# Multiplying one output projection into the next attention's query, key and value weights, on chip

**Profile.** The page is one execution under the profiler, slowest core; times in us unless marked ns, Lnnn a source line. Parts: engine busy times, 40 slices in busy tenths (PEclk is TensorE's granted clock), DMA queues, the critical chain, the costliest instruction groups (busy, mean ns, idle before and its releaser), DMA issues. The chain is left out here.

```text
span 4335.6 us, 105204 instructions
## 1 busy us (share of the span) xinstructions
PE 3831.1 (88%) x33858; PEld 2873.9 (66%) x33868; DVE 3024.0 (70%) x5614; ACT 2559.3 (59%) x4629; POOL 936.6 (22%) x1363
## 2 busy tenths in 40 slices
PE   6569989999999996999699989989999997885995
PEld 2257767777777774777466666666666665663784
DVE  8823279899899993222688878878888886676324
ACT  2422168788788882222577777767777775443231
POOL 2400000000000000000444444444445441000245
PEclk9789989999999998999799999999999998997997
DMA  1255465546456433333899999999999996433469
GB/s 71 87 180 181 148 171 148 144 132 162 123 148 158 129 97 132 128 134 113 270 322 322 330 295 327 324 325 295 331 328 326 323 329 210 132 122 124 144 212 334
DMA packets 381725, 900.52 MB, mean 208 GB/s; under 512 B 68738, under 2 KB 138114, under 8 KB 381058
## 3 DMA queue, kind: packets, MB, share of 16 engines
q1 hardware_dynamic: 310242, 601.76, 42.9%
q0 software_dynamic: 69216, 288.93, 21.7%
q10 hardware_dynamic: 1728, 3.15, 0.2%
HBM read 503.99 MB, written 389.60 MB: 206 GB/s over the span
## 5 line engine op out<-in xcount | busy, mean ns | idle before, releaser
L1147 DVE CUSTOM_DVE_ANT_0 ab_scores<-ab_scores,ab_added 128x1024 f32<-128x1024 f32 x512 | 630.0, 1231 | 269.3 <-PE ab_scores L1227 224.4
L617 DVE CUSTOM_DVE_ANT_0 aa_scores<-aa_scores,aa_added 128x1024 f32<-128x1024 f32 x512 | 628.8, 1228 | 104.0 <-PE aa_scores L680 100.3
L584 ACT ACTIVATE aa_prob<-aa_scores,aa_negmax 128x1024 f32<-128x1024 f32 x512 | 570.8, 1115 | 144.4 <-DVE aa_negmax L617 137.3
L1084 ACT ACTIVATE ab_prob<-ab_scores,ab_negmax 128x1024 f32<-128x1024 f32 x512 | 570.8, 1115 | 119.3 <-DVE ab_negmax L1147 110.1
L1207 PE MATMUL ab_bank<-ab_ident,ab_prob 128*128 128x128 f32 x4096 | 624.5, 276 | 11.1 <-DVE ab_u_sb L1134 2.4
L1207 PEld LDWEIGHTS ab_bank<-ab_ident,ab_prob 128*128 128x128 f32 x4096 | 502.6, 141 | 132.5 <-DVE ab_u_sb L1134 33.3
L1215 PE MATMUL ab_bank<-ab_r,ab_q 128*128 128x384 f32 (+2 forms) x1152 | 520.7, 461 | 78.0 <-DVE ab_r L1116 22.5
L691 PE MATMUL aa_bank<-aa_ident,aa_prob 128*128 128x128 f32 x4096 | 535.9, 274 | 0.8 <-DVE aa_probT L634 0.8
L691 PEld LDWEIGHTS aa_bank<-aa_ident,aa_prob 128*128 128x128 f32 x4096 | 482.3, 141 | 72.3 <-issue 2.0
L932 POOL DMA_DIRECT2D ab_added<-position_scores x512 | 274.4, 536 | 719.2 <-DMA position_scores<-ab_u_sb 563.3
L680 PE MATMUL aa_scores<-aa_k,aa_q 128*128 128x512 f32 x1024 | 373.9, 446 | 38.0 <-issue 14.9
(11 more groups left out here) (269 smaller groups left out, 6381.7 us busy)
## 6 DMA issues: line engine op xcount, KB each, us to landing
position_scores<-ab_u_sb SPq DMA_DIRECT2D x512, 132.0 KB, 5.6
aa_added<-prior_bias SPq DMA_DIRECT2D x128, 512.0 KB, 3.8
ab_added<-position_scores POOLq DMA_DIRECT2D x128, 512.0 KB, 7.9
position_scores<-ab_u_sb SPq DMA_DIRECT2D x512, 116.0 KB, 4.7
ab_added<-position_scores POOLq DMA_DIRECT2D x128, 448.0 KB, 5.9
position_scores<-ab_u_sb SPq DMA_DIRECT2D x512, 100.0 KB, 4.2
ab_added<-position_scores POOLq DMA_DIRECT2D x128, 384.0 KB, 5.5
position_scores<-ab_u_sb SPq DMA_DIRECT2D x512, 84.0 KB, 3.7
```

What stands on the lines that cost most here:

```text
L584: act.activation(prob[u % NP][:, :], scores[u % 2][:, :], ACT.Exp, bias=negmax[:, u % 4:u % 4 + 1], scale=-1.0, accum_out=den[:, tt % 2, h ...
L617: dve.tensor_tensor_reduce(out=dst[:, :], in0=dst[:, :], in1=added[tt % NADD][:, :], scale=-SCALE, scalar=3e38, op0=ALU.add, op1=ALU.min, ...
L1084: act.activation(prob[u % NP][:, :], scores[u % 2][:, :], ACT.Exp, bias=negmax[:, u % 4:u % 4 + 1], scale=-1.0, accum_out=den[:, tt % 2, h ...
L1147: dve.tensor_tensor_reduce(out=dst[:, :], in0=dst[:, :], in1=added[u % NADD][:, :], scale=-SCALE, scalar=3e38, op0=ALU.add, op1=ALU.min, a ...
```

**Starting point.**

- time, median of 3 runs: 4336.5 us (4332.41 to 4348.3)
- profiled execution: its own time, its span: 4337.25 us, 4335.6 us
- TensorE (PE) busy: 3831.1 us, 88%
- VectorE (DVE) busy: 3024.0 us, 70%
- ScalarE (ACT) busy: 2559.3 us, 59%
- GpSimd (POOL) busy: 936.6 us, 22%
- granted TensorE clock, mean: 0.949 of full speed

**Computes.**

```python
def cond(x, ...):                                   # first attention
    Q, K, V = x @ Wq.T + bq, x @ Wk.T + bk, x @ Wv.T + bv
    ...                                             # softmax with a prior: heads -> out
    return out @ Wo.T + bo                          # first output projection
def attn(c, ...):                                   # second attention, relative positions
    Q, K, V = c @ Wq.T + bq, c @ Wk.T + bk, c @ Wv.T + bv
    ...
    return out @ Wo.T + bo
x = x + attn(cond(x))
x = x + ffn(cond2(x))                               # adapter, then 8 experts, top 2
```

**Modification.** A new block, `folded_projection_block`, takes the place of `projection_block` for pb; pa keeps the old one. Before its loop it turns the output weight on TensorE, splits it, multiplies it into each of the three weights (48 matmuls of three products each), splits the products as they leave PSUM, and multiplies the output bias into three bias vectors with float32 matmuls. The loop has the stages q, k and v, which read x_hi and x_lo directly; the bias of v is added as v is evicted. Lines that only allocate, and the parts of the loop that stay as they were, are left out.

```diff
--- before.py
+++ after.py
...
+def folded_projection_block(nc, io, tag, source, weights, biases, q_d, k_d, v_d):
...
+    stages = ["q", "k", "v"]
...
+        NBANK = 4
+        bank = [m.ps(f"bank{i}", [P, CH]) for i in range(NBANK)]
+        turned = [m.ps(f"turned{i}", [P, D]) for i in range(2)]
+        shift_cols, shift_row = m.ps("shift_cols", [P, 2, KT]), m.ps("shift_row", [P, D])
...
+        groups = [(n, j) for n in stages for j in range(4)]
+        body = [(s, n, j) for s in range(2) for n, j in groups]
+        GT = len(body)
+        with_hi = [g for g, (_, n, _) in enumerate(body) if n != "v"]
+        NHI = len(with_hi)
+        bias_col = {"q": 0, "k": 1}
...
+            def _(sp):
+                sp.dma_start(ident[:, :], io["ident"]).then_inc(ident_loaded, 16)
+                for n, src in enumerate([wo_d] + [w_d[name] for name in stages]):
+                    if n == 2:
+                        sp.wait_ge(wo_turned, KT)
+                        sp.sem_inc(passed)
+                    if n == 3:
+                        sp.wait_ge(in_lo_done, 1)
+                        sp.sem_inc(passed)
+                        sp.wait_ge(shifted, 1)
+                        sp.sem_inc(passed)
+                    sp.dma_start(w_in[n % 2][:, :, :], src.rearrange("(k p) n -> p k n", p=P))\
+                        .then_inc(w_loaded[n % 2], 16)
+                    if n == 0:
+                        for c, col in enumerate(biases):
+                            sp.dma_start(cols[:, c, :], col).then_inc(cols_loaded, 16)
...
+            def _(act):
+                for c in range(KT):
+                    act.wait_ge(wo_turned, c + 1)
+                    act.activation(wo_hi[:, c, :], turned[c % 2][:, :], ACT.Identity).then_inc(wo_hi_done, 1)
+                def split_weight(n):
+                    i = (n + 1) % 2
+                    act.wait_ge(w_loaded[i], 16 * ((n + 1) // 2 + 1))
+                    if n >= 2:
+                        act.wait_ge(fold_done, KT * (n - 1))
+                    act.activation(in_hi[n % 2][:, :, :], w_in[i][:, :, :], ACT.Identity).then_inc(in_hi_done, 1)
+                split_weight(0)
+                for n, name in enumerate(stages):
+                    if n + 1 < len(stages):
+                        split_weight(n + 1)
+                    for j in range(KT):
+                        act.wait_ge(fold_done, KT * n + j + 1)
+                        act.activation(w_hi[name][:, j, :], bank[(KT * n + j) % NBANK][:, :], ACT.Identity)\
+                            .then_inc(fold_hi_done, 1)
+                act.wait_ge(cols_loaded, 16 * len(biases))
+                def split(b, s):
+                    act.wait_ge(x_loaded[s], b * 16 + 16)
+                    act.wait_ge(chunk_done[s], b + ONE)
+                    for k in range(KT):
+                        act.activation(x_hi[s][:, k, :], x_in[s][:, k, :], ACT.Identity,
+                                       bias=cols[:, 0, k:k + 1]).then_inc(x_hi_done, 1)
+                act.wait_ge(shift_taken, 2)
+                with act.Fori(0, B) as b:
+                    split(b, 0)
+                    for g, (s, name, j) in enumerate(body):
+                        if g == GT // 4:
+                            split(b, 1)
+                        if name == "v":
+                            continue
+                        act.wait_ge(stored[g % NST], b * (32 * GT // NST) + (32 * (g // NST) + ONE))
+                        act.wait_ge(group_done, b * GT + (g + 1))
+                        act.activation(st_hi[g % NST][:, :], bank[g % NBANK][:, :], ACT.Identity,
+                                       bias=folded[:, bias_col[name], j:j + 1]).then_inc(hi_done, 1)
+            @block.vector
+            def _(dve):
+                dve.wait_ge(cols_loaded, 16 * len(biases))
+                dve.tensor_copy(shift[:, :, :], cols[:, 1, :].rearrange("p (k a) -> p k a", a=1)
+                                .to_broadcast([P, KT, P])).then_inc(shift_ready, 1)
+                for c in range(KT):
+                    dve.wait_ge(wo_hi_done, c + 1)
+                    dve.tensor_tensor(wo_lo[:, c, :], turned[c % 2][:, :], wo_hi[:, c, :].bitcast(F32), ALU.subtract)\
+                        .then_inc(wo_lo_done, 1)
+                def split_weight(n):
+                    dve.wait_ge(in_hi_done, n + 1)
+                    dve.tensor_tensor(in_lo[n % 2][:, :, :], w_in[(n + 1) % 2][:, :, :],
+                                      in_hi[n % 2][:, :, :].bitcast(F32), ALU.subtract).then_inc(in_lo_done, 1)
+                split_weight(0)
+                for n, name in enumerate(stages):
+                    if n + 1 < len(stages):
+                        split_weight(n + 1)
+                    for j in range(KT):
+                        f = KT * n + j
+                        dve.wait_ge(fold_hi_done, f + 1)
+                        dve.tensor_tensor(w_lo[name][:, j, :], bank[f % NBANK][:, :],
+                                          w_hi[name][:, j, :].bitcast(F32), ALU.subtract).then_inc(fold_free, 1)
+                dve.wait_ge(shifted, len(stages))
+                dve.tensor_tensor(folded[:, :, :], shift_cols[:, :, :], cols[:, 2:4, :], ALU.add)\
+                    .then_inc(shift_taken, 1)
+                dve.tensor_copy(v_row[:, :], shift_row[:, :]).then_inc(shift_taken, 1)
+                dve.wait_ge(shift_taken, 2)
+                dve.sem_inc(bank_free, NBANK)
+                def split(b, s):
+                    dve.wait_ge(x_hi_done, b * (2 * KT) + (s + 1) * KT)
+                    for k in range(KT):
+                        ins = dve.scalar_tensor_tensor(out=x_lo[s][:, k, :], in0=x_in[s][:, k, :],
+                                                       scalar=cols[:, 0, k:k + 1],
+                                                       in1=x_hi[s][:, k, :].bitcast(F32),
+                                                       op0=ALU.add, op1=ALU.subtract)
+                    ins.then_inc(x_lo_done[s], 1)
+                with dve.Fori(0, B) as b:
+                    split(b, 0)
+                    for g, (s, name, j) in enumerate(body):
+                        if g == GT // 4:
+                            split(b, 1)
+                        src = bank[g % NBANK][:, :]
+                        if name == "v":
+                            dve.wait_ge(stored[g % NST], b * (32 * GT // NST) + (32 * (g // NST) + ONE))
+                            dve.wait_ge(group_done, b * GT + (g + 1))
+                            dve.tensor_tensor(st_v[g % NST][:, :], src, v_row[:, :], ALU.add).then_inc(bank_free, 1)
...
+                        dve.wait_ge(hi_done, b * NHI + (with_hi.index(g) + 1))
+                        dve.scalar_tensor_tensor(out=st_lo[g % NST][:, :], in0=src,
+                                                 scalar=folded[:, bias_col[name], j:j + 1],
+                                                 in1=st_hi[g % NST][:, :].bitcast(F32), op0=ALU.add, op1=ALU.subtract)\
+                            .then_inc(bank_free, 1)
+            @block.tensor
+            def _(pe):
+                pe.wait_ge(ident_loaded, 16)
+                pe.wait_ge(w_loaded[0], 16)
+                for c in range(KT):
+                    if c >= 2:
+                        pe.wait_ge(wo_lo_done, c - 1)
+                    for k in range(KT):
+                        last = pe.transpose(turned[c % 2][:, k * P:(k + 1) * P], w_in[0][:, k, c * P:(c + 1) * P],
+                                            ident[:, :])
+                    last.then_inc(wo_turned, 1)
+                def fold_bias(n, name):
+                    raw = w_in[(n + 1) % 2]
+                    pe.wait_ge(w_loaded[(n + 1) % 2], 16 * ((n + 1) // 2 + 1))
+                    if name == "v":
+                        for k in range(KT):
+                            last = pe.matmul(shift_row[:, :], shift[:, k, :], raw[:, k, :],
+                                             start=(k == 0), stop=(k == KT - 1))
+                    else:
+                        for j in range(KT):
+                            for k in range(KT):
+                                last = pe.matmul(shift_cols[:, n, j:j + 1], raw[:, k, j * P:(j + 1) * P],
+                                                 cols[:, 1, k:k + 1], start=(k == 0), stop=(k == KT - 1))
+                    last.then_inc(shifted, 1)
+                def fold(n, name):
+                    pe.wait_ge(in_lo_done, n + 1)
+                    for j in range(KT):
+                        f = KT * n + j
+                        if f >= NBANK:
+                            pe.wait_ge(fold_free, f - NBANK + 1)
+                        last = None
+                        for k in range(KT):
+                            for wa, xa in ((wo_hi, in_hi[n % 2]), (wo_hi, in_lo[n % 2]), (wo_lo, in_hi[n % 2])):
+                                first = last is None
```

(132 more changed lines are left out.)

**Predicted.** TensorE was taken to bound the kernel where the change acts. The loop loses 98 us and the work ahead of it costs 42 us, so 56 us saved: 4336.5 - 56 = about 4281 us, range 4264 to 4302.

**Effect.** Faster: a run takes 1.3% less time than it did.

The kernel with the change takes 4279.1 us (median of 4 runs, 4273.53 to 4285.82) against 4340.26 us (4 runs, 4332.41 to 4348.3) before. The ratio is 0.9866, with a 95% interval from 0.9852 to 0.988: 58 us saved, 52 to 64 by the interval. Its profiled execution took 4285.82 us, with a span of 4284.1 us.

A forecast was written before the change was run, and what follows sets the result against it.

The forecast's parts named there:

- The loop loses 98 us: Loop of pb: becomes pa's loop, a quarter fewer matmuls and no 13.1 us wait on c_lo, about 98 us less.
- The fold is fully exposed, 144 matmuls for 36 us: Ahead of pb's loop: 144 fold matmuls at 0.25 us cost 36 us, none hidden, since TensorE has nothing else there.
- The output weight lands at 1652.8 us as before: Start of block pb: the output weight's load was claimed to land at 1652.8 us, unchanged from the kernel before.
- Turning, splitting and the first bias product take 10 us: Before the fold matmuls: turning the output weight, splitting it and the query weight, and first bias product, some 10 us.
- The later bias products 8 us: Ahead of pb's loop: the two later bias products, counted as 20 float32 matmuls at 0.4 us, an estimated 8 us.
- the tail 7.3 us: Just ahead of pb's loop: last split and bias 2 us, then the split of x, 2.54 and 2.74 us.
- The loop's start: Start of pb's loop: claimed near 1714 us, about 42 us later than 1672.7 us, from the work ahead of it.
- The strongest way to slower, half clock through the whole fold: Fold at half clock adds 36 us, bias products cost 40 us, not 8; time about 4349 us; slower given 0.02.
- Behind the loop nothing changes: After pb's loop: nothing changes, and block ab only starts earlier by the amount saved, 56 us.

**Why the prediction was right, and which two of its steps missed.**

The forecast was 4281 us, within 4264 to 4302; measured were 4279.1 us. The main cause of the outcome is that a quarter of the second projection loop is gone: 384 of 1536 matmuls at 0.228 us, 87.6 us, and with them 11.8 us in which the q, k and v stages waited for the output projection of their chunk. The fold that replaces it delays the loop by 39.2 us.

**The loop loses 98 us.** Measured 99.4 us (386.1 to 286.7 us). The step rested on the first projection block of the same kernel, which already had the loop that the second one would get, 287 us for 1152 matmuls. The chip confirmed its parts: with the four stages kept but q, k and v freed of the output stage, the loop lost 11.8 us, where the waits of TensorE had shown 13.1 us, and the kernel took 4324.6 us, 13 us less than before; with the output projection left out, and so a loop of three stages with nothing folded ahead of it, the loop took 286.9 us, and the kernel 4227.06 us.

**The fold is fully exposed, 144 matmuls for 36 us.** Measured 36.0 us for the three folds, and with one product in place of three the loop started 22.2 us sooner for 96 matmuls fewer. The step that nothing hides it held. That the size fits to the tenth is partly chance: the price of 0.25 us held the stalls of the first projection loop, while the fold ran 132 matmuls at about 0.23 us and twelve at 0.43 us.

**The output weight lands at 1652.8 us as before.** This step failed. The block also starts 1.3 us earlier here, so the place in the block is what counts: the weight was there 6.3 us after the block's first load, not 12.7. It is issued second, ahead of the bias loads and of two loads of heads (1 MB each, issued by GpSimd), where it used to be issued fifth, behind them; with the four bias loads put back ahead of it, it took 13.1 us again. An issue order in the diff was read past.

**Turning, splitting and the first bias product take 10 us.** This step failed as well, the other way: 15.0 us from the output weight to the first fold matmul. It was summed from the lengths of the splits, as if the query weight were already there, and had no term for that load. The query weight landed near 1653.3 us, 8 us behind the output weight and 14.4 us after the block's first load; TensorE waited for it with the turn done, and only then made the first bias product, 6.96 us at half clock, since its 16 float32 matmuls are 32 instructions in the trace. TensorE also stood for 3.4 us within the turn, because VectorE first waited for biases that were now queued behind the weight, but that was over before the query weight came.

Both misses come from the one change of order. With the four bias loads put first again the output weight was there after 13.1 us and the fold began 10.9 us later, close to the 12.7 and 10 us of the forecast; the loop started only 2.6 us later than in the kernel after, though the output weight had moved by 6.8 us, because in the kernel after it is the query weight, and not the output weight, that sets the start. In the kernel after the two errors, 6.3 us too late and 5.0 us too short, nearly cancel. That is luck in the sum and not accuracy in the parts: the load that did set the start, and that the forecast does not have, landed 14.4 us after the first load, near the 12.7 us that it gave to another.

**The later bias products 8 us, the tail 7.3 us.** Measured 6.5 us between the folds and 7.8 us from the last fold matmul to the loop. The price of 0.4 us for each of 20 float32 matmuls fits neither product, and the sum is near by luck: the 16 of the key weight took 3.5 us, 0.22 us each, the four of the value weight 3.0 us, 0.76 us each. The loop's start was forecast 42 us later than before and was 39.2 us later.

**The strongest way to slower, half clock through the whole fold.** It did not come about. Windows of the kernel after over the transposes, the first 12 fold matmuls, the rest of the fold, the idle time ahead of the loop and the loop's first matmuls (window, length, busy time and instructions of TensorE, its weight loads, VectorE, ScalarE and GpSimd, granted clock, DMA share, GB/s):

```profile
1645.20:1660.20 15.00, 10.67 (x48) 9.93 (x49) 5.57 (x7) 6.21 (x6) 0.00 (x0) 0.50 0.69 249
1660.20:1665.50 5.30, 5.30 (x13) 4.17 (x14) 2.02 (x1) 0.00 (x0) 0.00 (x0) 0.50 0.55 198
1665.50:1702.80 37.30, 37.22 (x173) 29.71 (x171) 9.90 (x12) 8.42 (x13) 0.00 (x0) 1.00 0.00 0
1702.80:1710.50 7.70, 0.00 (x0) 0.00 (x0) 4.10 (x7) 3.11 (x5) 0.00 (x0) 0.74 0.00 0
1710.50:1715.00 4.50, 4.47 (x14) 3.60 (x15) 0.00 (x0) 0.12 (x1) 0.75 (x1) 0.68 0.50 162
```

The clock stands at 0.50, which is 1.2 GHz, through the turn and the first twelve fold matmuls (about 0.43 us from start to start), and at 1.00, 2.4 GHz, for the remaining 132 (about 0.23 us). Two neighbours from either stretch, in the timeline of the kernel after (start, modelled duration):

```profile
1661.69 0.63 PE L644 MATMUL pb_bank<-pb_in_hi,pb_wo_hi 128*128 128x512 f32 x1
...
1662.12 0.63 PE L644 MATMUL pb_bank<-pb_in_lo,pb_wo_hi 128*128 128x512 f32 x1
...
1666.24 0.39 PE L644 MATMUL pb_bank<-pb_in_hi,pb_wo_hi 128*128 128x512 f32 x1
...
1666.46 0.39 PE L644 MATMUL pb_bank<-pb_in_lo,pb_wo_hi 128*128 128x512 f32 x1
```

Only 12 x 0.2 = 2.4 us were lost to it in the fold, and 3.3 us in the first bias product (6.8 us from its start to the fold, where the same product for the key weight took 3.5 us). It falls in the 7.7 us in which TensorE does nothing ahead of the loop, so the loop starts at half clock again, as it did before the change. The Trainium skill, in "TensorE: Matmul & The Clock Gate", Part 1, knows the same two levels and puts a matmul of 512 columns at 426.7 ns at the lower and 215.7 ns at the upper; the trace agrees at the lower (0.43 us) and is a little slower at the upper (0.22 to 0.23 us).

**Behind the loop nothing changes.** Held within the spread, with a caution for whoever compares two spans. The second attention took 1539.1 us in the profiled execution before and 1548.7 us after, and in the experiments 1535.0 to 1547.2 us, with the same instructions and DMA engines at 0.96 to 0.97. By two single executions the change would seem worth 51.5 us; the block that it touches shows 60.2 us, and the runs 58 us (52 to 64), which leaves room for a lasting effect of a few us on the blocks behind.

**What to carry to other kernels.**

Where a change turns one block into the shape that another block of the same kernel has, that other block's length is the best price for it, stalls included. Work moved ahead of a loop costs its full length if the bounding engine has nothing else to do there, so it is priced by matmuls at that engine's pace and then by the chain of loads and splits in front of it. That chain is read from the order of the issues in the code, each load with all that is issued ahead of it, and up to the last load that the work needs: bringing one load forward gains only until the next one binds. Two errors of 5 us in it can hide each other.

**What the runs showed of the hardware.**

A small load came late behind a large one. The four bias loads of 2 KB, with the time from issue to landing as the last column, issued behind the 1 MB weight in the kernel after:

```profile
pb_cols<-in_abv SPq DMA_DIRECT2D x1, 2.0 KB, 4.9
...
pb_cols<-in_bbk SPq DMA_DIRECT2D x1, 2.0 KB, 8.3
```

and the same two issued ahead of it, with the biases put first:

```profile
pb_cols<-in_abv SPq DMA_DIRECT2D x1, 2.0 KB, 1.7
...
pb_cols<-in_bbk SPq DMA_DIRECT2D x1, 2.0 KB, 4.2
```

The last one took 8.3 us behind the weight and 4.2 us ahead of it, issued 0.34 us after the first load of heads; in the kernel before, issued 0.13 us ahead of the heads, it took 1.7 us. The Trainium skill, in "DMA: Bandwidth & Descriptors", section "Queues, rings and completion order", says that descriptors are consumed in ring order and that an engine takes turns between the queues that have work; the trace agrees, with the small loads late behind a large one of their own queue, and the weight at 5.9 us when issued 1.07 us ahead of the heads on the other queue and at 10.8 us when issued 0.82 us behind them.

A float32 matmul stands in the trace as two instructions: the 16 matmuls of a bias product for q or k are 32 instructions of one column, 6.96 us at the lower clock and 3.5 us at the upper. Each of them comes with a load of 128x128 weights, and in the first product these loads are busy for 6.90 of the 6.96 us, so these rows fit a product that is priced by its weight loads and not by its one column; no run separates the two.
